# Post-norm tower layer on eight cores: M in a ring of three and a unit further ahead, output-weight low parts one a turn, and the last four mixer units' y in SBUF with low parts on GpSimd

### Which function is being tuned?

```python
# h = x after a token kernel (an SSM kernel over tokens), shape (8, 256, 512)
def attn(h):                       # a Mamba-2 like mixer, chunks of 64 tokens
    proj = h @ W_in.T              # gate 4096 | hidden 4096 + B 128 + C 128 | dt 64
    h_BC = silu(causal_conv4(proj[hidden, B, C]) + conv_b)
    dt   = softplus(proj[dt] + dt_bias);  Hdt = hidden * dt
    M    = G * L_tri               # G = C.B per chunk, L_tri = decays by head
    y    = M @ Hdt (+ the chunk state's term) + D * hidden
    yf   = y * silu(gate)
    yn   = norm_w * yf * rsqrt(mean(yf * yf) + eps)
    return yn @ W_out.T
h = layernorm(h + attn(h))
h = layernorm(h + (silu(h @ Wg.T) * (h @ Wu.T)) @ Wd.T)   # 2048 hidden
```

### What was edited?

- M gets a ring of three buffers instead of two. From unit 12 on the scan and M are made two units ahead instead of one (two scans in the turn of unit 12).
- The output weight's low part is taken once a turn (k+1), instead of twice in turn 28 and at k+2 after it. The one of unit 31's weight comes in the turn of u = 29.
- For u from 28 on, y times the gate is written to `fy` in SBUF instead of in place in PSUM; ScalarE reads it there, and its low part is made by GpSimd instead of VectorE.
- VectorE's order for u from 28 on: the scan first, then y, Hdt of the next unit, y times the gate. The extra turn at the end falls away.
- The sum of squares moves to GpSimd one unit sooner.
- GpSimd makes the low part of entry NJ+2 = 34 (the second feed-forward unit's weights) after the layer norm's end instead of before it.

```diff
+MRING = 3
+AHEAD = 12
-        M = sb("M", [P, 2, 2, CP, CHUNK])
+        M = sb("M", [P, MRING, 2, CP, CHUNK])
+        scans = lambda u: [] if u + 1 < 0 else [u + 1] if u < AHEAD else [u + 1, u + 2] if u == AHEAD else [u + 2] if u + 2 < NJ else []
+        in_sbuf = lambda u: u >= LATE - 1
+        y_read = lambda u: fy[:, u % 2] if in_sbuf(u) else y_of(u)
 # ScalarE
-                nc.scalar.activation(sq[:, u % 2], y_of(u), ACT.Square).then_inc(s["sq"], 1)
+                nc.scalar.activation(sq[:, u % 2], y_read(u), ACT.Square).then_inc(s["sq"], 1)
-                if 0 <= k - 1 < NJ:
-                    scan_start(k - 1)
+                for ahead in scans(u + 1):
+                    scan_start(ahead)
-                    nc.scalar.activation(ys[0][:, u % 3], y_of(u), ACT.Copy).then_inc(s["yhi"], 1)
+                    nc.scalar.activation(ys[0][:, u % 3], y_read(u), ACT.Copy).then_inc(s["yhi"], 1)
 # VectorE
+            def add_square(u):
+
+                dve.wait_ge(s["sq"], u)
+                wait(dve, s["sqa"], u - 1)
+                if u == 1:
+                    nc.vector.tensor_copy(sqa, sq[:, 0]).then_inc(s["sqa"], 1)
+                else:
+                    tt(sqa if u < LATE - 1 else sqs[:], sqa, sq[:, (u - 1) % 2], ALU.add).then_inc(s["sqa"], 1)
+
-            for k in range(NJ + LAG + 1):
+            for k in range(NJ + LAG):
                 u = k - LAG
-                if 0 <= u <= LATE:
+                if 0 <= u < LATE:
                     dt_hidden(u)
-                if LATE <= u < NJ - 1:
-                    scan(u + 1)
-                if u == LATE:
-                    low_y(u - 1)
-                if u == NJ:
-                    low_y(u - 1)
+                if u >= LATE - 1:
+                    for ahead in scans(u):
+                        scan(ahead)
...
-                    if u == LATE - 1:
-                        scan(u + 1)
-                    if LATE < u < NJ:
-                        low_y(u - 1)
-                    if LATE <= u < NJ - 1:
+                    if LATE - 1 <= u < NJ - 1:
                         dt_hidden(u + 1)
-                    if 1 <= u <= LATE:
-                        dve.wait_ge(s["sq"], u)
...
+                    if 1 <= u < LATE - 1:
+                        add_square(u)
                     dve.wait_ge(s["sg"], u + 1)
                     dve.wait_ge(s["y1"], 2 * u + 2)
-                    tt(y_of(u), y_of(u), sg[:, u % RING, :], ALU.mult).then_inc(s["y"], 1)
-                if u + 1 == 0:
-                    scan(0)
-                if LAG <= k < LATE:
+                    if u > LATE:
+                        dve.wait_ge(s["yhi"], u - 1)
+                        dve.wait_ge(s["sq"], u - 1)
+                        dve.wait_ge(s["ylo"], u - 1)
+                    tt(y_read(u), y_of(u), sg[:, u % RING, :], ALU.mult).then_inc(s["y"], 1)
+                    if u == LATE - 1:
+                        add_square(u)
+                if u < 0:
+                    for ahead in scans(u):
+                        scan(ahead)
+                if LAG <= k < NJ - 1:
                     take_out_low(k + 1)
-                if LATE - 1 <= k < LATE + 2:
-                    take_out_low(k + 2)
-                if 0 < u + 1 < LATE:
-                    scan(u + 1)
+                if u == LATE:
+                    take_out_low(NJ)
+                if 0 <= u < LATE - 1:
+                    for ahead in scans(u):
+                        scan(ahead)
 # GpSimd
-                if 0 <= u + 1 < NJ:
-                    pool.wait_ge(s["Z"], u + 2)
-                    if u + 1 == 0:
+                for ahead in scans(u):
+                    pool.wait_ge(s["Z"], ahead + 1)
+                    if ahead == 0:
                         pool.wait_ge(b["Gc"], 2)
-                    wait(pool, s["Y"], u)
-                    tt(M[:, (u + 1) % 2], Z[:, (u + 1) % 2], G[:].unsqueeze(1).to_broadcast([P, 2, CP, CHUNK]), ALU.mult).then_inc(s["M"], 1)
-                if LATE < u < NJ:
+                    wait(pool, s["Y"], ahead - MRING + 1)
+                    tt(M[:, ahead % MRING], Z[:, ahead % 2], G[:].unsqueeze(1).to_broadcast([P, 2, CP, CHUNK]), ALU.mult).then_inc(s["M"], 1)
+                if LATE <= u < NJ:
...
+                if in_sbuf(u) and u < NJ:
+
+                    pool.wait_ge(s["yhi"], u + 1)
+                    wait(pool, s["po"], u - 2)
+                    tt(ys[1][:, u % 3], fy[:, u % 2], ys[0][:, u % 3].bitcast(F32), ALU.subtract).then_inc(s["ylo"], 1)
...
+            pool.wait_ge(mid.done[1], 1)
             take_low(NJ + 2)
-            pool.wait_ge(mid.done[1], 1)
 # TensorE
-                                                      Hdt[rows, u % 2, cp, h, :], M[rows, u % 2, h, cp, :], start=True, stop=True)
+                                                      Hdt[rows, u % 2, cp, h, :], M[rows, u % MRING, h, cp, :], start=True, stop=True)
```

More of the change, by code:

```diff
@@ L765, in _ @@
                     dve.wait_ge(s["Y"], u + 1)
-                    wait(dve, s["sq"], u if u < LATE else u - 1)
+                    if u < LATE:
+                        wait(dve, s["sq"], u)
                     if u == LATE:
@@ L775, in _ @@
                             trY[:, q, 0:CP * CHUNK].rearrange("p (c l) -> p c l", c=CP), ALU.mult, ALU.add).then_inc(s["y1"], 1)
-                    if u == LATE - 1:
-                        scan(u + 1)
-                    if LATE < u < NJ:
-                        low_y(u - 1)
-                    if LATE <= u < NJ - 1:
-                        dt_hidden(u + 1)
-                    if 1 <= u <= LATE:
-                        dve.wait_ge(s["sq"], u)
[L785 to L789, removed]
+                    if LATE - 1 <= u < NJ - 1:
+                        dt_hidden(u + 1)
+                    if 1 <= u < LATE - 1:
+                        add_square(u)
                     dve.wait_ge(s["sg"], u + 1)
                     dve.wait_ge(s["y1"], 2 * u + 2)
-                    tt(y_of(u), y_of(u), sg[:, u % RING, :], ALU.mult).then_inc(s["y"], 1)
-                if u + 1 == 0:
-                    scan(0)
-                if LAG <= k < LATE:
-                    take_out_low(k + 1)
-                if LATE - 1 <= k < LATE + 2:
-                    take_out_low(k + 2)
-                if 0 < u + 1 < LATE:
-                    scan(u + 1)
+                    if u > LATE:
[9 more added lines that the diff above has]
+                if LAG <= k < NJ - 1:
+                    take_out_low(k + 1)
+                if u == LATE:
[3 more added lines that the diff above has]
+                        scan(ahead)
                 if 0 <= u < LATE - 1:
```

### What does the profiler show before the change?

The page is one execution under the profiler, slowest core; times in us unless marked ns, Lnnn a source line. Parts: engine busy times, 40 slices in busy tenths (PEclk is TensorE's granted clock), DMA queues, the critical chain, the costliest instruction groups (busy, mean ns, idle before and its releaser), DMA issues.

```text
span 297.0 us, 8483 instructions; the slowest of 8 cores (296.6 to 297.0 us)
## 1 busy us (share of the span) xinstructions
PE 263.6 (89%) x2477; PEld 239.0 (80%) x2477; DVE 212.6 (72%) x573; ACT 167.7 (56%) x363; POOL 178.7 (60%) x143
## 2 busy tenths in 40 slices
PE   0057899899999999999999999997979999999990
PEld 0057699889898989989899998885779899999980
DVE  4998976888898989889898988989763232233215
ACT  2161559857666675766667576667145455445331
POOL 0789586565747566574746656443433978888810
PEclk9999999999999999999999999999999999999996
DMA  6894035999678475395695445770205755300001
GB/s 126 195 330 159 4 108 151 273 341 175 201 162 194 149 212 181 114 233 156 195 189 168 159 130 193 200 214 15 96 14 168 221 184 179 104 1 2 1 0 72
DMA packets 10253, 44.33 MB, mean 149 GB/s; under 512 B 1760, under 2 KB 2656, under 8 KB 10208
## 3 DMA queue, kind: packets, MB, share of 16 engines
q1 hardware_dynamic: 10208, 43.79, 51.2%
HBM read 43.19 MB, written 0.59 MB: 147 GB/s over the span
## 4 chain that ended last, share of the span: by engine, by line
DVE 36%; PE 34%; issue 17%; ACT 8%; DVEq 2%; ACTq 0%; POOL 0%; POOLq 0%
PE bank L208 21%; DVE cv L717 9%; PE bank L1084 9%; DVE wolo L659 5%; DVE Z L725 5%; ACT cv L449 5%; DVE bank L774 3%; DVE bank L273 2%; DVE bank L792 2%; ACT sq L432 1%; PE bank L1030 1%; ACT L253 1%; PE bank L217 1%; DVE tok_T L272 1%; DVE tok_T L278 1%
## 5 line engine op out<-in xcount | busy, mean ns | idle before, releaser
L901 POOL TENSOR_TENSOR wlo<-stage,whi 128x1024 fp32r<-128x1024 f32 x49 | 122.7, 2506 | 15.4 <-DVE acc L839 7.6
L208 PE MATMUL bank<-hhi,whi 128*128 128x268 f32 (+1 forms) x260 | 76.7, 295 | 0.0
L208 PE MATMUL bank<-hhi,wlo 128*128 128x268 f32 (+1 forms) x260 | 74.1, 285 | 0.0
L208 PE MATMUL bank<-hlo,whi 128*128 128x268 f32 (+1 forms) x260 | 73.9, 284 | 0.0
L1084 PE MATMUL bank<-wohi,ys 128*128 128x512 f32 x192 | 71.1, 412 | 0.8 <-ACT ys L478 0.6
L948 POOL TENSOR_TENSOR M<-Z,G 128x256 f32<-128x256 f32 x32 | 23.6, 737 | 64.4 <-DVE Z L725 64.4
L717 DVE SCALAR_TENSOR_TENSOR cv<-bank,par,cv 128x256 f32<-128x256 f32 x96 | 46.4, 484 | 19.2 <-ACT cv L449 12.3
L346 ACT ACTIVATE whi<-stage 128x1024 fp32r<-128x1024 f32 x49 | 51.9, 1059 | 13.2 <-DMA stage<-in_w_mix 8.0
L208 PEld LDWEIGHTS bank<-hhi,whi 128*128 128x128 f32 x260 | 48.9, 188 | 1.5 <-issue 0.2
L208 PEld LDWEIGHTS bank<-hlo,whi 128*128 128x128 f32 x260 | 49.0, 189 | 1.1
L208 PEld LDWEIGHTS bank<-hhi,wlo 128*128 128x128 f32 x260 | 48.8, 188 | 0.0
(11 more groups left out here) (181 smaller groups left out, 502.1 us busy)
## 6 DMA issues: line engine op xcount, KB each, us to landing
stage<-in_w_mix SPq DMA_DIRECT2D x32, 768.0 KB, 5.3
stage<-in_w_ffn SPq DMA_DIRECT2D x16, 768.0 KB, 5.1
DEC<-decay SPq DMA_DIRECT2D x16, 256.0 KB, 6.5
stage<-in_w_bc SPq DMA_DIRECT2D x1, 512.0 KB, 6.1
out<-acc SPq DMA_DIRECT2D x2, 256.0 KB, 2.3
tok_x<-in_x SPq DMA_DIRECT2D x1, 136.0 KB, 2.6
par<-in_par SPq DMA_DIRECT2D x1, 128.0 KB, 6.5
w_dt<-in_w_dt SPq DMA_DIRECT2D x1, 128.0 KB, 8.2
```

The source lines that it names most:

```text
L208: mm = nc.tensor.matmul(outs, wx[i % WSLOTS][:, wcol], hx(k), start=(k == 0 and nth == 0), stop=(k == KE - 1 and nth == 2))
L901: tt(wlo[i % WSLOTS][:], stage[i % STAGES][:, 0:2 * E], whi[i % WSLOTS][:].bitcast(F32), ALU.subtract).then_inc(wt["lo"], 1)
```

### What were the times without the change?

| what | value |
|---|---|
| time, median of 3 runs | 298.96 us (298.58 to 313.52) |
| profiled execution, its own time | 298.52 us |
| its span, slowest core | 297.0 us (cores 296.6 to 297.0) |
| granted TensorE clock, by core | 0.992 to 0.997 |
| TensorE busy | 263.6 us (89%) |
| VectorE busy | 212.6 us (72%) |
| GpSimd busy | 178.7 us (60%) |
| ScalarE busy | 167.7 us (56%) |
| mixer units in the trace | about 52 to 212 us |
| feed-forward units in the trace | from 221 us on |

### Did it help?

The edit cost 0.97% of the run time.

The changed kernel is slower: ratio to the kernel before 1.0097, 95% interval 1.0053 to 1.014. Core 4's span went from 296.7 to 299.7 us: +3.0 us.

The account below looks back on a forecast made before the run. TensorE was taken to pace the steady mixer, and a VectorE, ScalarE and TensorE round the tail. 298.96 - 0.6 (slipping turn) - 1.4 (tail), with 0 for GpSimd's late weight low part, gave about 297.0 us, range 295.6 to 298.7.

Parts of the forecast that it names:

- The turn with two output-weight low parts: Late mixer turn: one low part a turn and M long ready remove TensorE's 0.63 us wait for M, -0.6 us.
- The steady turns: Steady mixer, TensorE busy 19.92 of 20 us: scan and M a unit sooner leave about 28 turns unchanged.
- The tail: Last units, bound by a round of VectorE, ScalarE and TensorE: less VectorE work and earlier Hdt, -1.4 us.
- the -1.4 us: Tail: last three rounds rolled forward, first sum of squares some 1.4 us sooner, norm chain moving with it.
- the start of the round: Tail: Hdt of the first late unit goes ahead of the gated y; TensorE had waited 1.18 us for Hdt.
- the forecast had 0.3 us: Tail, counted against the gain: one scan now ahead of the last convolution, about 0.3 us.
- GpSimd's part: Tail: low parts of y at GpSimd's pace, 0.74 us each, mostly hidden behind the high part's products.
- GpSimd's late weight low part: Feed-forward start: the 2.37 us operation follows the layer norm; two end about 5 us after it, in time; counted 0.
- the way to a slower kernel that the prediction named: Feed-forward start: TensorE waits for GpSimd, 2.4 us behind; gain and part of one operation lost, about 300 us; no separate chance.

### Why was the prediction wrong?

**The main cause, which the prediction did not see: a wait in the wrong place of ScalarE's order, paid at the switch.** The kernel took 301.6 us where 297.0 us were predicted (295.6 to 298.7). The prediction said that making scan and M a unit sooner "moves work off no path, so about 28 turns stay as long as they are". It counted nothing for the turns in which the look-ahead is introduced, and judged it only by where it leads. The buffers of `one` and Z are still two. ScalarE's start of a unit's scan waits until Z of the unit two before it is written. In the turns of u = 11 and 12 ScalarE's list of starts reaches u+3, and so asks for Z of u+1, which VectorE writes near the end of that same turn. ScalarE issues this start ahead of the silu of the gate. It stood there 3.59 and 3.69 us, and the gate's bank came free late. TensorE, whose trace shows no idle time there before, waited 1.05 and 1.33 us for that bank, and behind it 0.29 and 0.20 us for Hdt and 0.46 us for M, 3.33 us in all. It took 6.81, 6.99 and 5.65 us for three turns that had taken 5.16, 5.14 and 5.16: +3.99 us. With only those two scan starts put at the end of ScalarE's turn the kernel took 298.1 us instead of 301.6 us, and the three turns 15.92 us; with the look-ahead taken out and all else kept, 298.5 us. In later turns the Z asked for was written a turn ago and nothing waits. The Trainium skill, "PSUM — Partial Sum Buffer", section "Engine vs sequencer instructions", says that the queues of ScalarE, VectorE and GpSimd are strict FIFO; the trace agrees: the silu followed the blocked start at once, 114.86 after 114.72 us, though the gate product that it reads had ended at 110.6 us.

**The turn with two output-weight low parts: right.** VectorE made two such low parts in one turn, 1.41 us, and TensorE waited 0.63 us for M behind them. The prediction took -0.6 us for making one a turn. The turn went from 5.81 to 5.16 us, -0.65 us, and stayed at 5.14 us without the look-ahead, so the spreading alone does it.

**The steady turns: a little off, to the good side.** The prediction had them unchanged. With M two units ahead they are mostly 5.12 us instead of 5.15 to 5.17 us in the middle of the mixer.

**The tail: right direction of each move, wrong sum.** The last rounds run from TensorE to VectorE to ScalarE and back. The prediction rolled them forward to a first sum of squares 1.4 us sooner, and took the norm chain to move with it. The chain did (11.06 us from there to the first feed-forward product, against 11.00 us), but the sum of squares came only 0.09 us sooner. From the M product of unit 28 to the first feed-forward product it is 21.69 us after and 21.72 us before. Offsets from that M product, core 4, in us:

| | last hidden silu | high part of unit 28 | its output products | M product of unit 31 | first sum of squares | feed-forward |
|---|---|---|---|---|---|---|
| before | 1.34 | 3.19 | 4.23 | 8.43 | 10.72 | 21.72 |
| after | 2.13 | 3.97 | 4.73 | 8.72 | 10.63 | 21.69 |
| scan start moved | 2.14 | 3.98 | 4.74 | 8.70 | 10.63 | 21.67 |
| look-ahead taken out | 2.10 | 3.94 | 4.70 | 9.24 | 11.21 | 22.20 |
| scan start moved, and the scan of unit 30 behind the convolution | 1.81 | 3.65 | 4.41 | 8.30 | 10.30 | 21.27 |
| scan start moved, low parts of the last four on VectorE | 1.85 | 3.69 | 4.44 | 9.39 | 12.07 | 23.09 |

Two terms of the -1.4 us failed; measured was -0.03 us. First, the start of the round: the forecast counted on TensorE's wait for Hdt, and that wait did halve, but the output products of unit 28 wait for ScalarE's high part (0.66 us), which stands behind the last hidden silu and a table load of 1.28 us. That silu came 0.79 us later in its turn (2.13 against 1.34), where the forecast had 0.3 us. Putting one scan back behind the last convolution moved it to 1.81 us and returned 0.40 us of the tail.

The rest of its lateness comes with VectorE, which makes Hdt of unit 28 1.21 us ahead of that unit's M product before, and 0.83 us ahead in the changed kernel. The look-ahead is not the reason, as without it it is 0.86 us and the silu comes at 2.10 us. The turn of 5.81 us that is gone may be: in the kernel with the low parts on VectorE, two cores, core 4 among them, had a longer turn of TensorE on the way, and there Hdt was 1.11 and 1.13 us ahead and the silu came at 1.85 and 1.83 us, against 0.82 us and 2.13 us on the other six. No run isolates this.

Second, GpSimd's part: M took 1.29 us instead of 0.74 us while VectorE's output-weight low part ran beside it, the low part of unit 29 ended at 209.95 us, and the output products of that unit to the next M product took 1.91 us instead of 1.56. This is read from the trace. No run shows that GpSimd's low parts are what made that stretch longer, as with them on VectorE it took 1.94 us.

Given y in SBUF, GpSimd is the better engine for the low parts: with the same order and the low parts on VectorE the tail was 1.42 us longer. That is no price of the low parts in the kernel before, where VectorE read y from PSUM and took 0.41 us for one, and not 0.78 to 0.95 us; the new order of the tail with y left in PSUM was not tried. How the rest of the missed gain divides over the rounds stays open.

**GpSimd's late weight low part: right, 0.** The prediction counted nothing for the weight low part that GpSimd now makes behind the layer norm. Measured from the first feed-forward product it starts about 10 us later than before, two of them end 4.71 us after the start, and the feed-forward part keeps its length, 75.98 against 75.99 us. GpSimd behind in the feed-forward part was also the way to a slower kernel that the prediction named, at about 300 us. The kernel did end slower, but by another way.

### What carries over to other kernels?

When a pipeline is deepened in the middle of a run, check the transition turns and not only the steady state: for every buffer that keeps its old depth, ask which engine waits for it, at what place in its program order, and what stands behind that wait. An early start that depends on the end of the same turn belongs behind everything that the turn's bottleneck needs from that engine. And a wait shortened on the bottleneck is worth only the distance to the next wait behind it, here a table load on ScalarE.

### What did the runs show of the hardware?

VectorE operations with two SBUF inputs and GpSimd operations that read SBUF stretched each other in these kernels. VectorE's low part took 0.43 us alone and 0.78 to 0.95 us beside a GpSimd operation, ending each time about 0.27 us after it (207.23 after 206.96); the scan took 0.93 us instead of 0.68 us beside M; and GpSimd's M took 1.26 to 1.29 us instead of 0.74 us beside VectorE's output-weight low part. In the kernel before, where the low part read y from PSUM, it took 0.41 us with a GpSimd operation running:

```profile
205.99 0.41 DVE L732 TENSOR_TENSOR ys<-bank,ys 128x256 fp32r<-128x256 f32 x1
```

```profile
205.78 0.74 POOL L948 TENSOR_TENSOR M<-Z,G 128x256 f32<-128x256 f32 x1 [1.95 <-DVE Z L725]
```

The Trainium skill, "SBUF — State Buffer", section "Who interferes with whom", states that a VectorE instruction with two SBUF inputs contends with a GpSimd instruction that reads SBUF and that the later of the two blocks fully, while one with at most one SBUF input, outside certain modes, does not. These rows agree in the main: the first of each pair kept its 0.74 us, the later one stretched, and the low part with one input in PSUM did not. So moving y from PSUM to SBUF, which lets GpSimd take the low parts, also takes from VectorE the form of the operation that GpSimd did not hold up here.
